# A graph layer with gathers and scatters: eight slots of gathered messages, paced edge loads, and a Pool write between indirect DMAs

## The chip, the cores and the metric

One Trainium2 chip; the kernel runs on one core. The metric is the device time of one execution in microseconds (us); lower is better. Engines are named as the profile names them: PE (matrix products; PEld is its weight load), DVE, ACT, POOL and SP. SP issues plain DMAs, POOL issues the indirect ones (a row per partition, addressed by a list of indices).

## What is computed

One layer of a graph network with a residual and a layer norm. There are N = 100,000 nodes of D = 256 values and 25,000 edges; each edge takes the message of node `dst` and adds it to node `src`. (The reference calls `src` the row and `dst` the column.)

```python
def mlp(h):
    return jax.nn.relu(h @ w1 + b1) @ w2 + b2
row, col = (edge_index[0], edge_index[1])        # src, dst
msgs = mlp(x[col])
agg = jax.ops.segment_sum(msgs, row, num_segments=x.shape[0])
gnn = mlp(x + agg)
x = _layernorm(x + gnn, axis=-1)
```

## The kernel before

The work falls into three parts, one after the other on each engine.

**The sort.** The edges are sorted by `src` on DVE (with transposes on PE), so that edges of one source lie side by side. From this come lists of indices: which `dst` an edge reads, which `x` row, and into which output row it goes (a row far outside for all edges but the last of a source, so that one write per source lands).

**The node part.** NG = 196 groups of 512 nodes. For each group PE runs both layers of the network in split float32 (three products each, L295 and L304, with the bias at L302), ACT copies the result to `ms` (a message, stored by SP to the DRAM tensor `messages`, L202), DVE adds x (L643) and takes the norm's sums, and the normalised rows `ys` are stored by SP (L211; L209 for the short last group). The norm's scaling of the four 256-column pieces of a group is shared: `AJ = 1` piece on ACT (L419), three on POOL (L256). Beside it POOL issues two indirect DMAs per group, which fetch the x rows of the edges (L244) and their `dst` (L237); SP stores the x rows to the DRAM tensor `sources`.

**The edge part.** EG = 49 groups of 512 edges, that is J = 4 indirect DMAs of 128 rows each per group. Called below, for edge group i:
- gather i: POOL's four indirect DMAs that read the messages of its edges into slot i mod ND of `md` (L285);
- transposes i: PE turns `md` and the x rows (L311), DVE scans along the edges of one source (L685), adds x (L698), and PE runs both layers again;
- y i: DVE adds the layer's result and x into `ys` slot i mod NY (L665);
- norm i: ACT scales it (four L451);
- scatter i: POOL's four indirect DMAs that write `ys` to the output rows (L276).

POOL runs its queue in order: for i = 0, 1, ...: scatter i - BEHIND (from i = BEHIND on), then gather i (while i < 49). Before, ND = 4 and BEHIND = 7. Gather i waits until transposes i - ND are done; scatter m waits for norm m; y m waits until scatter m - 4 has landed, since `ys` has NY = 4 slots. SP loads, for each edge group, the x rows (`xs<-sources`, L185, 512 KB) and a table that says which edges share a source (`same<-same_row`, L189, 256 KB); `load_edge` issues them all behind the last node store, as far as their slots are free.

The functions that the change touches, and what calls them:

Of the kernel before, what the change touches and what calls it, by code (L numbers as in the profile page):

```python
# [5 lines left out]
P = 128  # L6
ALU = mybir.AluOpType
# [4 lines left out]

J = 4
ROWS = J * P
AJ = 1


def gnn_kernel(nc, x, xt, src, dst, w1, w2, b1, b2, out):
    N, D = x.shape
# [22 lines left out]
    with ExitStack() as ctx:  # L42
# [10 lines left out]
        sources = nc.dram_tensor("sources", (EG, P, J, D), F32, kind="Internal").ap()  # L53
        same_row = nc.dram_tensor("same_row", (EP,), F32, kind="Internal").ap()

        NT, NX, NY, NV, NM, ND, NB = 6, 8, 4, 3, 4, 4, 3
        BEHIND = 7

        w1f, w2f = sb("w1f", [P, KD, D]), sb("w2f", [P, KD, D])
        w1h, w1l = sb("w1h", [P, KD, D], F32R), sb("w1l", [P, KD, D], F32R)  # L60
# [6 lines left out]
        eps = sb("eps", [P, 1])  # L67


        src_q, number = sb("src_q", [P, QE], I32), sb("number", [P, QE], I32)  # L70
# [21 lines left out]
        xg = sb("xg", [P, NB, J, D])  # L92


        md = sb("md", [P, ND, J, D])
        same = sb("same", [P, NM, ROWS])
        agg = xtt[:, 0:2]

        xt_ps = ps("xt_ps", [P, KD, ROWS])
        hid_ps = ps("hid_ps", [P, KD, ROWS])  # L100
# [40 lines left out]
        x_tail = x[(NG - 1) * ROWS:N, :].rearrange("(p j) d -> p j d", j=J)  # L141
        out_tail = out[(NG - 1) * ROWS:N, :].rearrange("(p j) d -> p j d", j=J)

        def uses(n, slot, slots):

            return len(range(slot, n, slots))

        @block.sync
        def _(sp):
            sp.wait_ge(s_pads, 1)  # L150
            sp.dma_start(src_q[0:Q, :], src.rearrange("(q r) -> q r", r=QE)).then_inc(s_list, 16)
            for tile, w in ((w1f, w1), (w2f, w2), (b1c, b1)):
                sp.dma_start(tile[:], w).then_inc(s_weights, 16)
            sp.dma_start(b2row[:], b2.rearrange("(a n) -> a n", a=1).broadcast_to([P, D])).then_inc(s_weights, 16)

            def load_node(s):
                if s >= NT:
                    sp.wait_ge(n_low, s - NT + 1)
                sp.dma_start(xtt[:, s % NT, :, :], xt[s]).then_inc(n_xt[s % NT], 16)
                if s >= NX:  # L160
                    sp.wait_ge(n_y, s - NX + 1)
                n = s % NX
                if s == NG - 1:
                    sp.dma_start(xs[0:TAIL, n, :, :], x_tail).then_inc(n_x[n], 16)
                else:
                    sp.dma_start(xs[:, n, :, :], x_groups[s]).then_inc(n_x[n], 16)

            for s in range(NT):
                load_node(s)
            sp.wait_ge(k_src, 1)  # L170
            sp.dma_start(prev_col[1:Q, :], src_qf[0:Q - 1, QE - 1:QE]).then_inc(k_cols, 16)
            sp.dma_start(next_col[0:Q - 1, :], src_qf[1:Q, 0:1]).then_inc(k_cols, 16)

            def load_edge(i):
                if i == 0:
                    for n in range(NB):
                        sp.wait_ge(p_stored[n], 16 * uses(EG, n, NB))
                    sp.wait_ge(s_same_out, 16)
                n = i % NX
                if i < NX:  # L180
                    last = max(g for g in range(NG) if g % NX == n)
                    sp.wait_ge(n_y, last + 1)
                else:
                    sp.wait_ge(e_y, i - NX + 1)
                sp.dma_start(xs[:, n, :, :], sources[i]).then_inc(e_source[n], 16)  # L185
                n = i % NM
                if i >= NM:
                    sp.wait_ge(e_scan, KD * (i - NM + 1))
                sp.dma_start(same[:, n, :], same_row[i * ROWS:(i + 1) * ROWS].rearrange("(a r) -> a r", a=1)  # L189
                             .broadcast_to([P, ROWS])).then_inc(e_same[n], 16)  # L190

            for s in range(NT, NG + 12):
                if s < NG:
                    load_node(s)
                if s == 17:
                    sp.wait_ge(k_same, 1)
                    sp.dma_start(same_row.rearrange("(q r) -> q r", r=QE), same_q[0:Q, :]).then_inc(s_same_out, 16)
                m = s - 9
                if 0 <= m < NG:
                    n = m % NV  # L200
                    sp.wait_ge(n_msg, m + 1)
                    sp.dma_start(msg_groups[m], ms[:, n, :, :]).then_inc(n_sent[n], 16)  # L202
                m = s - 10
                if 0 <= m < NG:
                    n = m % NY
                    sp.wait_ge(n_norm_a, m + 1)
                    sp.wait_ge(n_norm_p, m + 1)
                    if m == NG - 1:
                        sp.dma_start(out_tail, ys[0:TAIL, n, :, :]).then_inc(n_stored[n], 16)  # L209
                    else:  # L210
                        sp.dma_start(out_groups[m], ys[:, n, :, :]).then_inc(n_stored[n], 16)  # L211
                i = (s - 11) // 4
                if s >= 11 and (s - 11) % 4 == 0 and i < EG:
                    n = i % NB
                    sp.wait_ge(p_x[n], 16 * J * (i // NB + 1))
                    sp.dma_start(sources[i], xg[:, n, :, :]).then_inc(p_stored[n], 16)
            for i in range(EG):
                load_edge(i)

        @block.gpsimd  # L220
        def _(pool):
# [27 lines left out]
            for g in range(NG + 3):  # L249
                if g < ET:  # L250
                    fetch_source(g)
                m = g - 3
                if m >= 0:
                    pool.wait_ge(n_shift, m + 1)
                    for j in range(AJ, J):
                        last = pool.tensor_scalar(ys[:, m % NY, j, :], ys[:, m % NY, j, :], rstd[:, m % 3, j:j + 1],  # L256
                                                  shift[:, m % 3, j:j + 1], ALU.mult, ALU.add)
                    last.then_inc(n_norm_p, 1)
                if g < ET:
                    find_dst(g)  # L260

            pool.wait_ge(p_dst, 16 * ET)
            pool.wait_ge(s_indices, 2)
# [2 lines left out]
            for i in range(EG + BEHIND):  # L266
                m = i - BEHIND
                if m >= 0:
                    if m == 0:
                        for n in range(NY):  # L270
                            pool.wait_ge(n_stored[n], 16 * uses(NG, n, NY))
                    n = m % NY
                    pool.wait_ge(e_norm, m + 1)
                    for j in range(J):
                        t = m * J + j
                        pool.indirect_dma_start(  # L276
                            out, bass.IndirectOffsetOnAxis(ap=out_idx[:, t:t + 1], axis=0),
                            ys[:, n, j, :], None, bounds_check=N - 1, oob_is_err=False).then_inc(e_stored[n], 16)
                if i < EG:
                    n = i % ND  # L280
                    if i >= ND:
# [33 lines left out]
        def _(pe):  # L315
# [44 lines left out]
            for i in range(-2, EG + 1):  # L360
# [7 lines left out]
                if t < EG:  # L368
                    pe.wait_ge(e_md[t % ND], 16 * J * (t // ND + 1))
                    if t >= 1:  # L370
                        pe.wait_ge(e_scan, KD * t)
                    transposes(xt_ps, md, t % ND).then_inc(e_turned, 1)
                    pe.wait_ge(e_source[t % NX], 16 * (t // NX + 1))
                    if t >= 1:
                        pe.wait_ge(e_low, t)
                    transposes(hid2_ps, xs, t % NX).then_inc(e_turned_x, 1)
                m = i - 1
                if m >= 0:
                    pe.wait_ge(e_hl, m + 1)
# [7 lines left out]
        def _(act):  # L387
# [8 lines left out]
            for g in range(-2, NG + 3):  # L396
# [18 lines left out]
                m = g - 3  # L415
                if m >= 0:
                    act.wait_ge(n_shift, m + 1)
                    for j in range(AJ):
# [41 lines left out]
        def _(dve):  # L460
# [195 lines left out]
            for i in range(-2, EG + 3):  # L656
                m = i - 2
                if 0 <= m < EG:
                    n = m % NY
                    dve.wait_ge(e_layer2, m + 1)  # L660
                    if m < NY:
                        dve.wait_ge(n_stored[n], 16 * uses(NG, n, NY))
                    else:
                        dve.wait_ge(e_stored[n], 16 * J * (m // NY))
                    dve.tensor_tensor(ys[:, n, :, :], out_ps[:], xs[:, m % NX, :, :], ALU.add).then_inc(e_y, 1)  # L665
                k = i + 1
                if 0 <= k < EG:
                    dve.wait_ge(e_high, k + 1)
# [75 lines left out]
```

## Time and profile before

| | us |
|---|---|
| median of 3 runs | 1838.35 (1838.27 to 1838.91) |
| the profiled execution, its own time | 1837.94 |
| its span, first to last instruction | 1835.8 |

| stretch of the span | us | what |
|---|---|---|
| 0 to 95 | 95 | the sort |
| 95 to 1300 | 1205 | the node part |
| 1300 to 1355 | 55 | the edge part fills: from gather 0 to scatter 0 |
| 1355 to 1787 | 432 | scatters and gathers by turns |
| 1787 to 1836 | 49 | the last seven scatters and the end |

How to read it: the chain that ended last is PE for 68% and POOL for 13% of the span, with 9% "issue", which is time in which an engine waited for nothing that the profile shows. Those shares are over the whole span; the change touches the last 540 us, where the chain runs over POOL's indirect DMAs.

### The profile page before, as it was taken

Reading aid. Unit: us, or ns where it says so; the run is one execution under the profiler, and the core shown is the slowest. Engines: PE = TensorE matmul, PEld = TensorE weight load, DVE = VectorE, ACT = ScalarE, POOL = GpSimd, SP = SyncE. Lnnn points to the kernel's source line nnn. Section 1 sums busy time; section 2 is a strip of 40 time slices with the busy share of each in tenths; the row PEclk is TensorE's granted clock in tenths of the full one; section 3 lists DMA queues with packets and bytes.
Section 4 is the critical chain, followed back from the end, with each engine's and each line's share of the span. In section 5 each row is a group of like instructions: output and inputs, shape, how many; then the busy total and the mean of one; then the engine's idle time right before and its main releaser. Section 6 shows DMA issues by size and latency. Waiting matters only on the chain.

```text
span 1835.8 us, 31720 instructions
## 1 busy us (share of the span) xinstructions
PE 1625.6 (89%) x10618; PEld 1467.3 (80%) x10618; DVE 1578.7 (86%) x3634; ACT 1251.8 (68%) x1815; POOL 1260.7 (69%) x1387
## 2 busy tenths in 40 slices
PE   0299999999999999999999999999498878787874
PEld 0199999999999999999999999999387767676764
DVE  8889888888888888888888888888498888888884
ACT  0088888888888888888888888887255554545453
POOL 0067777777777777777777777777647777777775
PEclk9999999999999999999999999999699999999997
DMA  3099999999999999999999999997745555555531
GB/s 154 0 329 386 385 386 386 384 389 384 388 385 385 386 388 384 388 385 386 385 387 386 388 385 386 389 384 295 255 146 178 171 178 173 177 170 178 172 115 68
DMA packets 169530, 551.81 MB, mean 301 GB/s; under 512 B 31002, under 2 KB 31338, under 8 KB 169368
## 3 DMA queue, kind: packets, MB, share of 16 engines
q1 hardware_dynamic: 134872, 475.46, 69.0%
q0 software_dynamic: 34496, 74.32, 12.2%
q8 instruction: 85, 1.39, 0.3%
q14 instruction: 77, 0.63, 0.1%
HBM read 295.93 MB, written 256.64 MB: 301 GB/s over the span
## 4 chain that ended last, share of the span: by engine, by line
PE 68%; POOL 13%; issue 9%; DVE 6%; ACT 2%; DMA 1%; POOLq 0%; DVEq 0%
PE out_ps L304 31%; PE hid_ps L295 31%; POOL out_dram L276 7%; POOL md L285 6%; PE out_ps L302 5%; DVE keys L474 2%; DMA md<-messages,dst_idx 1%; DVE turned L474 1%; PE xt_ps L311 1%; DVE xtt L685 1%; ACT ys L451 1%; DVE hid_ps L698 0%; DVE stats L615 0%; DVE hl L691 0%; ACT hh L446 0%
## 5 line engine op out<-in xcount | busy, mean ns | idle before, releaser
L256 POOL TENSOR_SCALAR ys<-ys,rstd,shift 128x256 f32<-128x256 f32 x588 | 495.5, 851 | 238.9 <-DVE shift L626 238.9
L304 PE MATMUL out_ps<-w2h,hl 128*128 128x256 f32 x1960 | 555.1, 283 | 0.0
L304 PE MATMUL out_ps<-w2l,hh 128*128 128x256 f32 x1960 | 553.0, 282 | 0.0
L304 PE MATMUL out_ps<-w2h,hh 128*128 128x256 f32 x1960 | 551.2, 281 | 0.0
L295 PE MATMUL hid_ps<-xth,w1h 128*128 128x512 f32 x980 | 388.8, 397 | 2.9 <-DVE hl L691 2.9
L295 PE MATMUL hid_ps<-xtl,w1h 128*128 128x512 f32 x980 | 389.8, 398 | 0.0
L295 PE MATMUL hid_ps<-xth,w1l 128*128 128x512 f32 x980 | 388.8, 397 | 0.0
L304 PEld LDWEIGHTS out_ps<-w2h,hh 128*128 128x128 f32 x1960 | 370.0, 189 | 6.0
L304 PEld LDWEIGHTS out_ps<-w2h,hl 128*128 128x128 f32 x1960 | 370.6, 189 | 0.0
L304 PEld LDWEIGHTS out_ps<-w2l,hh 128*128 128x128 f32 x1960 | 369.0, 188 | 0.0
L406 ACT ACTIVATE hid_ps<-hid_ps,b1c 128x512 f32<-128x512 f32 x392 | 259.3, 662 | 150.3 <-PE hid_ps L295 150.3
L643 DVE TENSOR_TENSOR ys<-out_ps,xs 128x1024 f32<-128x1024 f32 x196 | 240.1, 1225 | 128.5 <-ACT ms L402 127.7
L615 DVE BATCH_NORM_STATS2 stats<-ys 128x6 f32<-128x256 f32 x980 | 342.5, 412 | 0.0
L244 POOL DMA_INDIRECT xg<-in_x_dram,read_idx x196 | 185.6, 947 | 151.8 <-DVE edge_idx L589 92.4
L302 PE MATMUL out_ps<-b2parts,ones 128*128 128x256 f32 x980 | 279.1, 285 | 5.8 <-DVE ys L665 3.3
L276 POOL DMA_INDIRECT out_dram<-ys,out_idx x196 | 195.6, 998 | 86.6 <-issue 59.6
L402 ACT COPY ms<-out_ps 128x1024 f32<-128x1024 f32 x196 | 198.9, 1015 | 74.1 <-PE out_ps L304 74.0
L520 DVE TENSOR_TENSOR xtl<-xtt,xth 128x1024 fp32r<-128x1024 f32 x196 | 240.2, 1226 | 0.3 <-PE hid_ps L295 0.3
L635 DVE TENSOR_TENSOR hl<-hid_ps,hh 128x1024 fp32r<-128x1024 f32 x196 | 233.6, 1192 | 1.1 <-ACT hh L414 0.9
L285 POOL DMA_INDIRECT md<-messages,dst_idx x196 | 187.9, 959 | 59.6 <-issue 58.2
L295 PEld LDWEIGHTS hid_ps<-xtl,w1h 128*128 128x128 f32 x980 | 185.1, 189 | 44.5
L237 POOL DMA_INDIRECT dst_idx<-in_dst_dram,edge_idx x196 | 193.8, 989 | 31.3 <-issue 30.8
(90 smaller groups left out, 2251.5 us busy)
## 6 DMA issues: line engine op xcount, KB each, us to landing
xtt<-in_xt_dram SPq DMA_DIRECT2D x196, 512.0 KB, 8.7
messages<-ms SPq DMA_DIRECT2D x196, 512.0 KB, 6.7
xs<-in_x_dram SPq DMA_DIRECT2D x195, 512.0 KB, 6.0
out_dram<-ys SPq DMA_DIRECT2D x195, 512.0 KB, 7.3
sources<-xg SPq DMA_DIRECT2D x49, 512.0 KB, 7.9
xs<-sources SPq DMA_DIRECT2D x49, 512.0 KB, 3.7
same<-same_row SPq DMA_DIRECT2D x49, 256.0 KB, 3.5
xg<-in_x_dram,read_idx POOLq DMA_INDIRECT x196
```

The costliest lines, as they stand in the source:

```text
L256: last = pool.tensor_scalar(ys[:, m % NY, j, :], ys[:, m % NY, j, :], rstd[:, m % 3, j:j + 1], shift[:, m % 3, j:j + 1], ALU.mult, ALU.add)
L276: pool.indirect_dma_start(out, bass.IndirectOffsetOnAxis(ap=out_idx[:, t:t + 1], axis=0), ys[:, n, j, :], None, bounds_check=N - 1, oob_is ...
L285: pool.indirect_dma_start(md[:, n, j, :], None, messages, bass.IndirectOffsetOnAxis(ap=dst_idx[:, t:t + 1], axis=0)).then_inc(e_md[n], 16)
L295: done = nc.tensor.matmul(to[:, m, :], w[:, k, m * P:(m + 1) * P], v[:, n, k, :], start=(at == 0), stop=(at == len(parts) - 1))
L302: nc.tensor.matmul(out_ps[:, j, :], ones[:], b2parts[:], start=True, stop=False)
L304: done = nc.tensor.matmul(out_ps[:, j, :], v[:, n, k, j * P:(j + 1) * P], w[:, k, :], start=False, stop=(at == len(parts) - 1))
L402: nc.scalar.copy(ms[:, m % NV, :, :], out_ps[:]).then_inc(n_msg, 1)
L406: nc.scalar.activation(node_hid_ps[g % 2][:, m, :], node_hid_ps[g % 2][:, m, :], ACT.Relu, bias=b1c[:, m:m + 1]).then_inc(n_relu, 1)
L520: dve.tensor_tensor(xtl[:, j % 2, :, :], xtt[:, j % NT, :, :], xth[:, j % 3, :, :].bitcast(F32), ALU.subtract).then_inc(n_low, 1)
L615: last = dve.bn_stats(stats[:, m % 2, j, :], ys[:, m % NY, j, :])
L635: dve.tensor_tensor(hl[:, k % 2, :, :], node_hid_ps[k % 2][:], hh[:, k % 2, :, :].bitcast(F32), ALU.subtract).then_inc(n_hl, 1)
L643: dve.tensor_tensor(ys[:, m % NY, :, :], out_ps[:], xs[:, m % NX, :, :], ALU.add).then_inc(n_y, 1)
```

## The change

Five things are done at once:

1. The gathered messages get ND = 8 slots in place of 4 (four of them in the tiles `xtt` 2 to 5 of the node part, which is why gather 4 waits for `n_low`), and BEHIND goes from 7 to 9, so scatter m now stands in front of gather m + 9.
2. `load_edge` is called for groups 0 to 2 inside the loop over the last node groups, and from group 3 on each load waits until gather i - 3 has landed.
3. The slots of the x rows are counted on from the node part (`slot_of`).
4. `AJ` goes: for the last two node groups ACT scales all four pieces (`by_scalar`) and POOL none.
5. In the edge part POOL writes one column of the tile `spacer` (`between`, a memset of 128x1) behind each of the 392 indirect DMAs, each time another column.

```diff
-        NT, NX, NY, NV, NM, ND, NB = 6, 8, 4, 3, 4, 4, 3
-        BEHIND = 7
+        NT, NX, NY, NV, NM, ND, NB = 6, 8, 4, 3, 4, 8, 3
+        BEHIND = 9
...
+        def md_of(i):
+
+            n = i % ND
+            return (md, n) if n < 4 else (more_md, n - 4)
...
+        def slot_of(i):
+
+            return (NG + i) % NX
+
+        def by_scalar(m):
+
+            return J if m >= NG - 2 else 1
...
             def load_edge(i):
                 if i == 0:
-                    for n in range(NB):
-                        sp.wait_ge(p_stored[n], 16 * uses(EG, n, NB))
                     sp.wait_ge(s_same_out, 16)
-                n = i % NX
+                if i >= 3:
+                    sp.wait_ge(e_md[(i - 3) % ND], 16 * J * ((i - 3) // ND + 1))
+                n = slot_of(i)
...
+                sp.wait_ge(p_stored[i % NB], 16 * (i // NB + 1))
...
+                if NG + 4 <= s < NG + 7:
+                    load_edge(s - NG - 4)
-            for i in range(EG):
+            for i in range(3, EG):
                 load_edge(i)
...
-                if m >= 0:
+                if 0 <= m < NG - 2:
                     pool.wait_ge(n_shift, m + 1)
-                    for j in range(AJ, J):
+                    for j in range(by_scalar(m), J):
...
+            def between():
+
+                written[0] += 1
+                pool.memset(spacer[:, written[0] - 1:written[0]], 0.0)
...
                             ys[:, n, j, :], None, bounds_check=N - 1, oob_is_err=False).then_inc(e_stored[n], 16)
+                        between()
...
                     if i >= ND:
                         pool.wait_ge(e_turned, i - ND + 1)
+                    elif i == 4:
+                        pool.wait_ge(n_low, NG)
                     for j in range(J):
                         t = i * J + j
                         pool.indirect_dma_start(
-                            md[:, n, j, :], None, messages,
+                            into[:, at, j, :], None, messages,
                             bass.IndirectOffsetOnAxis(ap=dst_idx[:, t:t + 1], axis=0)).then_inc(e_md[n], 16)
+                        between()
```

POOL's queue before, where the node part passes into the edge part (28 gathers in a row are the groups 0 to 6; x9 are the scalings of the last three node groups):

```order
L244 DMA xg<-in_x_dram,read_idx 128x256
L256 TENSOR_SCALAR ys<-ys,rstd,shift 128x256 x3
L237 DMA dst_idx<-in_dst_dram,edge_idx 128x1
L256 TENSOR_SCALAR ys<-ys,rstd,shift 128x256 x9
L285 DMA md<-messages,dst_idx 128x256 x28
L276 DMA out_dram<-ys,out_idx 100000x256 x4
```

The same place now, down to the first two gathers (L259, L271, L252 and L311 are the old L244, L256, L237 and L285):

```order
L259 DMA xg<-in_x_dram,read_idx 128x256
L271 TENSOR_SCALAR ys<-ys,rstd,shift 128x256 x3
L252 DMA dst_idx<-in_dst_dram,edge_idx 128x1
L271 TENSOR_SCALAR ys<-ys,rstd,shift 128x256 x3
L311 DMA md<-messages,dst_idx 128x256
L282 MEMSET spacer 128x1
```

Six scalings are gone from in front of gather 0, and each indirect DMA has a memset behind it; nine gathers (36 DMAs) now stand in front of scatter 0.

SP's queue before, at the end of the node part and with its waits (the last source store, the last node stores, then the edge loads):

```order
L216 DMA sources<-xg 128x1024 [waits p_x0]
L202 DMA messages<-ms 128x1024 [waits n_msg]
L211 DMA out_dram<-ys 128x1024 [waits n_norm_p,n_norm_a]
L209 DMA out_dram<-ys 40x1024 [waits n_norm_p,n_norm_a]
L185 DMA xs<-sources 128x1024 [waits s_same_out,p_stored2,n_y,p_stored1,p_stored0]
L189 DMA same<-same_row 128x512
L185 DMA xs<-sources 128x1024 [waits n_y]
```

The same queue now (L198 and L202 are the edge loads of before, L215 the message store, L224 and L222 the node stores):

```order
L198 DMA xs<-sources 128x1024 [waits p_stored2,n_y]
L202 DMA same<-same_row 128x512
L215 DMA messages<-ms 128x1024 [waits n_msg]
L224 DMA out_dram<-ys 128x1024 [waits n_norm_p,n_norm_a]
L229 DMA sources<-xg 128x1024 [waits p_x0]
L215 DMA messages<-ms 128x1024 [waits n_msg]
L224 DMA out_dram<-ys 128x1024 [waits n_norm_p,n_norm_a]
L222 DMA out_dram<-ys 40x1024 [waits n_norm_p,n_norm_a]
L198 DMA xs<-sources 128x1024 [waits p_stored0,n_y,e_md0]
```

The load of group 2 stands two message stores before the end, and that of group 3 now waits for gather 0 (`e_md0`), where nothing but free slots held it before.

## Rows read from the trace of the kernel before

**Rows 1.** Windows: us, busy PE, PEld, DVE, ACT, POOL; granted clock; DMA share; GB/s
```profile
1355.00:1787.00 432.00, 349.94 (x2372) 312.01 (x2370) 379.61 (x684) 229.94 (x381) 329.47 (x337) 0.98 0.54 169
```

**Rows 2.** Waits, 1355 to 1787 us: who for whom, us in total, times, longest
```profile
PE xt_ps L311 <- DMA md<-messages,dst_idx: 79.6, 40, 2.6
```

**Rows 3.** Timeline of POOL, scatter 4 and gather 9: start, us, what, idle before
```profile
1385.92 1.02 POOL L276 DMA_INDIRECT out_dram<-ys,out_idx  x1 [0.30 <-issue]
...
1391.14 0.99 POOL L285 DMA_INDIRECT md<-messages,dst_idx  x1 [0.30 <-issue]
1392.43 0.96 POOL L285 DMA_INDIRECT md<-messages,dst_idx  x1 [0.30 <-issue]
...
1396.20 1.02 POOL L276 DMA_INDIRECT out_dram<-ys,out_idx  x1 [0.30 <-issue]
```

**Rows 4.** Timeline of POOL, gather 0 (first, second and last DMA) and scatter 0
```profile
1300.08 0.98 POOL L285 DMA_INDIRECT md<-messages,dst_idx  x1
1301.37 0.95 POOL L285 DMA_INDIRECT md<-messages,dst_idx  x1 [0.30 <-issue]
...
1303.87 0.95 POOL L285 DMA_INDIRECT md<-messages,dst_idx  x1 [0.30 <-issue]
...
1355.12 1.02 POOL L276 DMA_INDIRECT out_dram<-ys,out_idx  x1 [20.28 <-ACT ys L451]
```

**Rows 5.** Timeline of SP: the last message store and the first edge load
```profile
1294.19 0.32 SPq L202 DMA_DIRECT2D messages<-ms  x1
...
1300.50 0.33 SPq L185 DMA_DIRECT2D xs<-sources  x1
```

**Rows 6.** DMA issues, 1280 to 1330 us: KB each, median us from issue to landing
```profile
messages<-ms SPq DMA_DIRECT2D x3, 512.0 KB, 2.6
```

**Rows 7.** Timeline of PE: transposes 0, and what ended the idle time before
```profile
1310.92 1.94 PE L311 MATMUL xt_ps<-ident,md 128*128 128x128 f32 x8 [17.80 <-DMA md<-messages,dst_idx]
```

**Rows 8.** Timeline of ACT: norm 0, norm 44 and norm 48
```profile
1352.11 2.08 ACT L451 ACTIVATE ys<-ys,shift,rstd 128x256 f32<-128x256 f32 x4
...
1799.19 2.08 ACT L451 ACTIVATE ys<-ys,shift,rstd 128x256 f32<-128x256 f32 x4
...
1819.07 2.08 ACT L451 ACTIVATE ys<-ys,shift,rstd 128x256 f32<-128x256 f32 x4 [0.44 <-DVE shift L626]
```

**Rows 9.** Timeline of DVE: y 3 and y 4, then y 44, y 45 and y 48
```profile
1366.79 1.21 DVE L665 TENSOR_TENSOR ys<-out_ps,xs 128x1024 f32<-128x1024 f32 x1
...
1375.74 1.21 DVE L665 TENSOR_TENSOR ys<-out_ps,xs 128x1024 f32<-128x1024 f32 x1
...
1785.67 1.21 DVE L665 TENSOR_TENSOR ys<-out_ps,xs 128x1024 f32<-128x1024 f32 x1
1795.97 1.21 DVE L665 TENSOR_TENSOR ys<-out_ps,xs 128x1024 f32<-128x1024 f32 x1
...
1814.83 1.22 DVE L665 TENSOR_TENSOR ys<-out_ps,xs 128x1024 f32<-128x1024 f32 x1 [3.27 <-PE out_ps L304]
```

**Rows 10.** Timeline of POOL: the first DMAs of gather 48 and of scatter 48
```profile
1781.86 0.98 POOL L285 DMA_INDIRECT md<-messages,dst_idx  x1 [0.30 <-issue]
...
1824.82 0.98 POOL L276 DMA_INDIRECT out_dram<-ys,out_idx  x1 [0.31 <-issue]
```

**Rows 11.** Chain that ended last: last DMA of gather 48, of scatter 47, to landing
```profile
1785.66 2.80 DMA md<-messages,dst_idx
...
1823.53 2.36 DMA out_dram<-ys,out_idx
```

**Rows 12.** Timeline of POOL, start of the program: memsets one behind the other
```profile
0.25 0.10 POOL L734 MEMSET const-float32-0.0<- 128x1 f32 x1 [0.25 <-issue]
0.28 0.10 POOL L734 MEMSET const-float32-1.0<- 128x1 f32 x1
```

**Rows 13.** Groups by line: busy and mean ns, then idle us just before, releaser
```profile
L237 POOL DMA_INDIRECT dst_idx<-in_dst_dram,edge_idx x196 | 193.8, 989 | 31.3 <-issue 30.8
```

More of the change, by code:

```diff
@@ L14 @@
 ROWS = J * P
-AJ = 1
 def gnn_kernel(nc, x, xt, src, dst, w1, w2, b1, b2, out):
@@ L66, in gnn_kernel @@
         ident = sb("ident", [P, P])
-        eps = sb("eps", [P, 1])
+        eps, spacer = sb("eps", [P, 1]), sb("spacer", [P, 2 * ET])
         src_q, number = sb("src_q", [P, QE], I32), sb("number", [P, QE], I32)
@@ L92, in gnn_kernel @@
         xg = sb("xg", [P, NB, J, D])
-        md = sb("md", [P, ND, J, D])
+        md = sb("md", [P, 4, J, D])
         same = sb("same", [P, NM, ROWS])
         agg = xtt[:, 0:2]
+        more_md = xtt[:, 2:6].rearrange("p n k r -> p n (k r)").rearrange("p n (j d) -> p n j d", d=D)
+        def md_of(i):
+            n = i % ND
+            return (md, n) if n < 4 else (more_md, n - 4)
         xt_ps = ps("xt_ps", [P, KD, ROWS])
@@ L175, in load_edge @@
                 if i == 0:
-                    for n in range(NB):
-                        sp.wait_ge(p_stored[n], 16 * uses(EG, n, NB))
                     sp.wait_ge(s_same_out, 16)
-                n = i % NX
+                if i >= 3:
+                    sp.wait_ge(e_md[(i - 3) % ND], 16 * J * ((i - 3) // ND + 1))
+                n = slot_of(i)
                 if i < NX:
-                    last = max(g for g in range(NG) if g % NX == n)
-                    sp.wait_ge(n_y, last + 1)
+                    sp.wait_ge(n_y, NG - NX + i + 1)
                 else:
                     sp.wait_ge(e_y, i - NX + 1)
+                sp.wait_ge(p_stored[i % NB], 16 * (i // NB + 1))
                 sp.dma_start(xs[:, n, :, :], sources[i]).then_inc(e_source[n], 16)
@@ L206, in _ @@
                     sp.wait_ge(n_norm_a, m + 1)
-                    sp.wait_ge(n_norm_p, m + 1)
+                    sp.wait_ge(n_norm_p, min(m + 1, NG - 2))
                     if m == NG - 1:
@@ L260, in _ @@
                     find_dst(g)
+            written = [0]
+            def between():
+                written[0] += 1
+                pool.memset(spacer[:, written[0] - 1:written[0]], 0.0)
             pool.wait_ge(p_dst, 16 * ET)
@@ L278, in _ @@
                             ys[:, n, j, :], None, bounds_check=N - 1, oob_is_err=False).then_inc(e_stored[n], 16)
+                        between()
                 if i < EG:
                     n = i % ND
+                    into, at = md_of(i)
                     if i >= ND:
                         pool.wait_ge(e_turned, i - ND + 1)
+                    elif i == 4:
+                        pool.wait_ge(n_low, NG)
                     for j in range(J):
@@ L371, in _ @@
                         pe.wait_ge(e_scan, KD * t)
-                    transposes(xt_ps, md, t % ND).then_inc(e_turned, 1)
-                    pe.wait_ge(e_source[t % NX], 16 * (t // NX + 1))
+                    transposes(xt_ps, *md_of(t)).then_inc(e_turned, 1)
+                    pe.wait_ge(e_source[slot_of(t)], 16 * (t // NX + 1))
                     if t >= 1:
                         pe.wait_ge(e_low, t)
-                    transposes(hid2_ps, xs, t % NX).then_inc(e_turned_x, 1)
+                    transposes(hid2_ps, xs, slot_of(t)).then_inc(e_turned_x, 1)
                 m = i - 1
@@ L417, in _ @@
                     act.wait_ge(n_shift, m + 1)
-                    for j in range(AJ):
+                    for j in range(by_scalar(m)):
                         last = nc.scalar.activation(ys[:, m % NY, j, :], ys[:, m % NY, j, :], ACT.Identity,
@@ L664, in _ @@
                         dve.wait_ge(e_stored[n], 16 * J * (m // NY))
-                    dve.tensor_tensor(ys[:, n, :, :], out_ps[:], xs[:, m % NX, :, :], ALU.add).then_inc(e_y, 1)
+                    dve.tensor_tensor(ys[:, n, :, :], out_ps[:], xs[:, slot_of(m), :, :], ALU.add).then_inc(e_y, 1)
                 k = i + 1
```

## The prediction, made before the changed kernel ran

> **What bounds the kernel now.** I read the page first, then the windows, POOL's timeline, the waits and the chain, for the edge part alone; the node part keeps its work but for the last two groups.
>
> While scatters and gathers alternate, POOL shows 329 of 432 us busy, DVE 380 and PE 350 [rows 1], so by busy shares POOL is third. The timeline says otherwise: POOL's DMAs stand 0.30 us apart with "issue" as the reason, that is with no wait, and scatter plus gather come round every 1396.20 - 1385.92 = 10.28 us [rows 3]. PE waits in nearly every group for the gather [rows 2]. So POOL is full: eight DMAs of about 0.98 us and eight gaps of 0.30. The others could go faster: early on, when gathers lie ready, y 3 and y 4 are 8.95 us apart [rows 9]. The reader is to see that a gap without a wait belongs to the busy time.
>
> Before that POOL stands still for 20.28 us in front of scatter 0, which waits for norm 0 [rows 4]. So the end of the kernel is: the time of scatter 0, plus 42 pairs of 10.28 us, plus a tail.
>
> **The change, part by part.** Sums are made against the profiled execution (1837.94, span 1835.8); it lies 0.4 us below the median of the runs, which I neglect.
>
> *Start.* Gather 0 starts at 1300.08 behind POOL's scalings [rows 4]. Without those it waits for the last message store, issued at 1294.19, which takes about 2.6 to land [rows 5, 6]: 1296.8. From norm 0's end (1352.11 + 2.08 = 1354.19) to scatter 0 (1355.12) a release costs 0.9 [rows 4, 8], so gather 0 starts at 1297.7. ACT's six extra pieces cost nothing: half a microsecond each by its four in 2.08 [rows 8], and ACT has no edge work until transposes 0 are scanned.
>
> *Paced loads.* Transposes 0 start at 1310.92 [rows 7], 7.05 after the last DMA of gather 0 (1303.87). In a quiet stretch this takes 2.80 [rows 11]. Between lies a burst of edge loads from 1300.50 on [rows 5], 512 and 256 KB each, which are now either done earlier or held until gather i - 3 has landed. So transposes 0 start at 1297.7 + 3.8 (three gathers' distance) + 2.85 = 1304.3, or 6.6 us earlier. From there to scatter 0 is PE, DVE and ACT work that the change leaves alone: 1355.12 - 1310.92 = 44.2. Scatter 0 moves to 1348.5.
>
> *Two more gathers ahead of scatter 0.* 36 gathers of 1.25 (1301.37 to 1303.87 is two of them [rows 4]) take 45 us and end at 1342.7: the idle 20.3 shrinks to about 6, and 40 pairs are left behind scatter 0, not 42. That takes 2 x 10.28 = 20.6 off.
>
> *What is late next: the tail.* Before, scatter 48 starts 1824.82 - 1781.86 = 43.0 after gather 48 [rows 10], with seven groups of scatters behind the last gather; now there are nine. By POOL alone that is 5.2 for gather 48 and eight groups at 4 x 1.29 = 5.16: 46.5. But `ys` still has four slots, and scatter m - 4 is now issued two pairs later relative to gather m, so y 44 waits for scatter 40. That begins 5.2 after gather 48, its fourth DMA 3.9 later, landing 2.4 after that [rows 11]: 11.5, against 1785.67 - 1781.86 = 3.8 before. y 45 follows one DVE round later (8.95) at 20.5, y 48 after 1814.83 - 1795.97 = 18.9 at 39.4, norm 48 ends 4.2 + 2.1 later [rows 8, 9]. Norm 44 ends 13.5 + 2.1 after y 44 [rows 8, 9], so scatter 44 can start 28.0 after gather 48, and scatter 48 four groups later at 48.7. I take 49: 6 us back. In the middle the same wait costs nothing: y m is free about 1 us after gather m + 5 starts, and norm m ends some 17 later, while scatter m's turn comes 36 after that gather.
>
> Without the memsets: -6.6 - 20.6 + 6 = **-21 us**.
>
> *The memsets.* 392 of them; 36 fall into POOL's idle time in front of scatter 0, some 16 into the tail's wait. About 340 are paid. No row shows a memset behind an indirect DMA, so I bound it. From below: memsets of one column start 0.03 us apart [rows 12], so the work of one is 0.03. A DMA that follows another operation is longer: 0.98 behind a scaling against 0.95 behind its like (1300.08 and 1301.37 [rows 4]), 0.99 and 1.02 for the first after a change of direction [rows 3]. If only the 0.03 counts, and every DMA then behaves as in a run of its kind (gathers 1.25, scatters 1.29 apart), a pair takes 4 x 1.284 + 4 x 1.323 = 10.43, 0.15 more. If each DMA is as long as the first after another operation (0.04 more), it takes 10.74, 0.46 more. I take the middle, 0.30 a pair or 0.038 a DMA, because a one-column write is smaller than what stands ahead in either row: 340 x 0.038 = **+13 us**.
>
> The rows of the memsets also show a duration of 0.10 each. The Trainium skill ("Perfetto Trace Analysis", GPSIMD Engine Instruction) says to time this engine by the distance of starts, since the reported end includes the acknowledged write. By its rule the sum stays at +13; by the 0.10 it would be the second rival below.
>
> In all -21 + 13 = -8: 1837.9 - 8 = **1830 us**, and 1823 to 1836 between the two prices of a pair.
>
> **Rivals.**
>
> *The gap closes.* Behind a scaling, the indirect DMA of L237 starts after 30.8 / 196 = 0.16 us, not 0.30 [rows 13]. If the 0.30 is something that one indirect DMA does to the next, a memset placed between could run inside it: 0.03 + 0.16 + 0.98 = 1.17 in place of 1.25, 0.08 x 340 = 26 us less than now, hence 1837.9 - 21 - 26 = 1791. If it only hides inside the gap, 1817. I put this case at 1804. For it: the shorter gap in nearly all of 196 instances. Against: the scaling before it takes time itself, and the gap's length is the same 0.30 in both directions, like a fixed piece of the DMA's own handling.
>
> *The memset costs more than its work (slower).* If it takes its shown 0.10 on top of the longer DMA (0.04), less 0.015 that the changes of direction cost now, that is 0.125 x 340 = 42: 1837.9 - 21 + 42 = 1859. If the 0.30 stays behind each DMA and 0.16 is added ahead of the next (0.30 + 0.10 + 0.16 + 0.98 = 1.54), it is 0.28 a DMA, +95, 1912. It decides from 21 / 340 = 0.062 us a DMA. For it: an operation between two others has never been free on POOL in these rows. Against: 0.03 between starts.
>
> *The slots give less.* The tail's wait for the four `ys` slots could take more than 6 us, or gather 0 could be delayed as before, by stores in place of loads. With 11 of the 21 lost and the memsets at +13: 1841. Against: each term has its own row.
>
> **How the numbers follow.** Forecast case 0.35, the gap closes 0.25, the memset costs more 0.27, the slots give less 0.10, anything else 0.03. A measurement of this kernel can tell about 0.2%, 3.7 us, from no change. The forecast case is faster but for its upper edge (0.29 faster, 0.06 same); the closing gap is faster; the dear memset is slower, but for prices close to 0.062 (0.05 same, 0.22 slower); the last rival falls on all three sides. Together faster 0.58, same 0.14, slower 0.28. The range runs from 1800, half of the closing gap's gain, to 1862, just over the first price of the dear memset; the far ends (1791, 1912) are the 2 in 10 left out.
>
> **What would show it.** Right: gather 0 near 1297.7, transposes 0 near 1304, an idle time of about 6 us in front of scatter 0, which starts near 1348; a pair of 10.4 to 10.7; DVE waiting for `out_dram<-ys` in front of the y of each group; scatter 48 some 49 us after gather 48. Wrong: a pair below 10.28 (the gap closes: look at the idle time in front of each indirect DMA) or above 10.8 (the memset is dear), or scatter 0 not before 1352 (the loads were not what delayed gather 0).

## The result and the profile after

| | before | after |
|---|---|---|
| median, us | 1838.31 (1837.43 to 1838.91) | 1814.65 (1813.83 to 1817.12) |
| profiled execution: its time | 1837.94 | 1815.05 |
| its span | 1835.8 | 1813.1 |

The ratio is 0.9875, with the interval [0.9862, 0.9887]: 23.7 us less, where 8 were forecast.

POOL's timeline after, in the places of [rows 3], [rows 4] and [rows 10] (start, us, what, idle before and its releaser): gather 0, the end of gather 8 with scatter 0, scatter 6 to scatter 7, gather 48, the first DMAs of scatters 44 and 48, and the last DMA.

```profile
1290.75 0.98 POOL L311 DMA_INDIRECT md<-messages,dst_idx  x1 [7.75 <-issue]
1291.71 0.12 POOL L282 MEMSET spacer<- 128x1 f32 x1
1292.03 0.95 POOL L311 DMA_INDIRECT md<-messages,dst_idx  x1 [0.19 <-issue]
1292.98 0.12 POOL L282 MEMSET spacer<- 128x1 f32 x1
1293.29 0.95 POOL L311 DMA_INDIRECT md<-messages,dst_idx  x1 [0.19 <-issue]
...
1335.49 0.11 POOL L282 MEMSET spacer<- 128x1 f32 x1
1342.16 1.02 POOL L298 DMA_INDIRECT out_dram<-ys,out_idx  x1 [6.55 <-ACT ys L478]
...
1403.86 1.03 POOL L298 DMA_INDIRECT out_dram<-ys,out_idx  x1 [0.19 <-issue]
...
1414.15 1.03 POOL L298 DMA_INDIRECT out_dram<-ys,out_idx  x1 [0.19 <-issue]
...
1748.67 0.99 POOL L311 DMA_INDIRECT md<-messages,dst_idx  x1 [0.19 <-issue]
...
1775.14 0.98 POOL L298 DMA_INDIRECT out_dram<-ys,out_idx  x1 [0.89 <-ACT ys L478]
...
1797.47 0.98 POOL L298 DMA_INDIRECT out_dram<-ys,out_idx  x1 [0.19 <-issue]
...
1801.34 0.98 POOL L298 DMA_INDIRECT out_dram<-ys,out_idx  x1 [0.19 <-issue]
```

The reader is to see four things.

- Idle time in front of scatter 0 is 6.55 us where it was 20.28 [rows 4].
- A pair (a scatter and a gather) still takes 1414.15 - 1403.86 = 10.29 us, as in [rows 3], with eight writes in it: a write starts where the DMA ends, shows 0.12, and 0.19 later the next DMA starts. That is the old 0.30 with a write inside.
- Scatter 48 starts 48.80 us after gather 48 (43.0 before).
- From the start of the last DMA to the end of the span it is 1813.1 - 1801.34 = 11.8 us, where before it was 7.1, from the last DMA below. The one long record of POOL in that time is a DRAIN at its end: 4.31 us before, 8.89 after (the views leave it out, the traces have it). This is the "drain" of the expectations.

```profile
1828.68 0.98 POOL L276 DMA_INDIRECT out_dram<-ys,out_idx  x1 [0.30 <-issue]
```

SP's last message store and PE's transposes 0, against [rows 5] and [rows 7]:

```profile
1287.27 0.32 SPq L215 DMA_DIRECT2D messages<-ms  x1
```

```profile
1297.96 1.94 PE L338 MATMUL xt_ps<-ident,md 128*128 128x128 f32 x8 [11.77 <-DMA md<-messages,dst_idx]
```

Gather 0 starts 1290.75 - 1287.27 = 3.5 us after the last message store, and transposes 0 start 3.4 us after the last DMA of gather 0 (1294.54), not 7.05. From transposes 0 to scatter 0 it is 44.2 us, as before. But the store itself stands at 1287.27, not 1294.19: 6.9 us are gained before the edge part begins, in a part that the prediction left alone.

Two stretches of that node part before, in windows with the columns of [rows 1]: 300 us of its middle, and its last group.

```profile
600.00:900.00 300.00, 300.00 (x1958) 272.95 (x1957) 265.00 (x638) 245.17 (x342) 218.65 (x246) 1.00 1.01 386
1288.00:1294.00 6.00, 3.58 (x28) 3.40 (x28) 3.20 (x11) 1.88 (x4) 1.63 (x3) 1.00 0.52 214
```

The same after:

```profile
600.00:900.00 300.00, 299.90 (x1970) 272.69 (x1969) 266.39 (x640) 246.45 (x345) 220.20 (x248) 1.00 1.02 388
1281.00:1287.00 6.00, 5.06 (x28) 4.89 (x28) 1.96 (x10) 1.67 (x3) 1.63 (x3) 0.72 0.95 382
```

In the middle PE is busy throughout in both, at the full clock, yet 1970 matrix products are on record where 1958 were. DVE's rows of y in the node part tell it without counting: from the first to the last but one of 196 groups it is 98.16 to 1288.17 before and 97.34 to 1279.76 after, that is 6.134 and 6.095 us a group, some 0.04 us less. In the last group it goes the other way: PE was granted 0.72 of its clock, and the last two y are 7.51 us apart, not 6.03.

What waits in the middle after, in pairs 7 to 39 (who for whom: us, times, longest):

```profile
ACT std L484 <- DVE mv L646: 99.8, 34, 3.5
PEld hid_ps L338 <- issue: 58.6, 28, 4.3
PE hid_ps L338 <- DVE xtl L698: 52.5, 25, 4.1
DVE ys L692 <- DMA out_dram<-ys,out_idx: 34.1, 29, 3.1
```

These are the four longest. PE's wait for gathered messages [rows 2] is nowhere in the list any more; DVE's wait for a landed scatter, which the list of before does not have, is.

### The profile page after: what moved, and what is told of

Read it like the earlier page. It is cut to its first block, busy times and chain, and to the rows that moved or that the text cites. A ratio compares the mean times of both kernels' runs of the same rounds, so it can differ in the third digit from the quotient of the medians.

```text
span 1813.1 us, 32159 instructions
## 1 busy us (share of the span) xinstructions
PE 1625.0 (90%) x10618; PEld 1472.4 (81%) x10618; DVE 1578.1 (87%) x3634; ACT 1257.4 (69%) x1821; POOL 1302.7 (72%) x1773
## 4 chain that ended last, share of the span: by engine, by line
PE 69%; POOL 16%; DVE 6%; issue 5%; DMA 2%; ACT 1%; POOLq 0%; DVEq 0%
PE out_ps L331 32%; PE hid_ps L322 31%; POOL out_dram L298 8%; PE out_ps L329 5%; POOL md L311 4%; POOL xtt L311 3%; DVE keys L501 2%; POOL spacer L282 2%; DMA out_dram<-ys,out_idx 1%; ACT ys L478 1%; DVE turned L501 1%; DVE xtl L698 0%; DVE xtt L712 0%; PE hid_ps L338 0%; ACT hh L473 0%
## 5 line engine op out<-in xcount | busy, mean ns | idle before, releaser
L271 POOL TENSOR_SCALAR ys<-ys,rstd,shift 128x256 f32<-128x256 f32 x582 | 492.6, 854 | 225.9 <-DVE shift L653 225.9
L331 PEld LDWEIGHTS out_ps<-w2h,hh 128*128 128x128 f32 x1960 | 374.4, 191 | 4.8
L331 PEld LDWEIGHTS out_ps<-w2h,hl 128*128 128x128 f32 x1960 | 374.5, 191 | 0.0
L331 PEld LDWEIGHTS out_ps<-w2l,hh 128*128 128x128 f32 x1960 | 373.7, 191 | 0.0
L259 POOL DMA_INDIRECT xg<-in_x_dram,read_idx x196 | 185.6, 947 | 151.0 <-DVE edge_idx L616 91.6
L252 POOL DMA_INDIRECT dst_idx<-in_dst_dram,edge_idx x196 | 193.8, 989 | 31.0 <-issue 30.7
L322 PEld LDWEIGHTS hid_ps<-xth,w1h 128*128 128x128 f32 x980 | 185.4, 189 | 37.4 <-issue 3.1
```

The source lines that it names most:

```text
L252: pool.indirect_dma_start(dst_idx[:, t:t + 1], None, dst, bass.IndirectOffsetOnAxis(ap=edge_idx[:, t:t + 1], axis=0)).then_inc(p_dst, 16)
L322: done = nc.tensor.matmul(to[:, m, :], w[:, k, m * P:(m + 1) * P], v[:, n, k, :], start=(at == 0), stop=(at == len(parts) - 1))
L331: done = nc.tensor.matmul(out_ps[:, j, :], v[:, n, k, j * P:(j + 1) * P], w[:, k, :], start=False, stop=(at == len(parts) - 1))
```

## The experiments

Twelve kernels ran. All ratios are to the kernel before, on the same chip.

| kernel | us | ratio [interval] |
|---|---|---|
| e1: after, no writes | 1814.29 | 0.9874 [0.9857, 0.9890] |
| e2: before, with the tile `spacer` | 1829.36 | 0.9953 [0.9937, 0.9970] |
| e3: before, with tile and writes | 1828.77 | 0.9954 [0.9938, 0.9971] |
| e4: after, wide writes | 1880.51 | 1.0234 [1.0217, 1.0251] |
| e5: e1, loads in a burst | 1818.79 | 0.9899 [0.9883, 0.9916] |
| e6: e1, 4 slots, BEHIND 7 | 1824.53 | 0.9930 [0.9913, 0.9946] |
| e7: e1, BEHIND 7 | 1828.52 | 0.9951 [0.9934, 0.9967] |
| e8: e1, BEHIND 10 | 1813.91 | 0.9870 [0.9854, 0.9886] |
| e9: e1, 4 slots, BEHIND 9 | 1812.37 | 0.9856 [0.9841, 0.9871] |
| e10: e9, six slots of results | 1812.12 | 0.9857 [0.9842, 0.9872] |
| e11: e9, eight slots of results, BEHIND 10 | 1807.93 | 0.9836 [0.9822, 0.9849] |
| e12: e9, eight semaphores | 1814.26 | 0.9869 [0.9854, 0.9884] |

### Do the writes cost anything, and what does their tile do?

**e1.** The tile stays, the writes go.

```diff
-                pool.memset(spacer[:, written[0] - 1:written[0]], 0.0)
```

> The changed kernel without the 392 one-column writes; the tile stays allocated, all else as changed. Theory (the write lies inside the 0.30 us that stand behind each indirect DMA anyway, but makes POOL's drain at the end longer, 8.9 us against 4.3): pairs stay at 10.28 us, gathers 1.25 apart with a gap of 0.30, the drain falls to 4.3 and the time to 1810. Rival (the writes save time, each gap would be longer without them now): pairs above 10.4, time above 1818. Rival (the drain is long for another reason, such as the 36 scatters behind the last gather): drain 8.9, time 1814 to 1815.

1814.29 against 1814.65: the writes cost nothing that can be told. A pair of e1, its first two DMAs and the first of the next pair:

```profile
1412.99 1.02 POOL L297 DMA_INDIRECT out_dram<-ys,out_idx  x1 [0.30 <-issue]
1414.32 1.00 POOL L297 DMA_INDIRECT out_dram<-ys,out_idx  x1 [0.30 <-issue]
...
1423.27 1.02 POOL L297 DMA_INDIRECT out_dram<-ys,out_idx  x1 [0.30 <-issue]
```

10.28, with gaps of 0.30. The end of the span stayed 11.7 us after the start of the last DMA, so the writes aren't what lengthens it, and the 1810 us that were expected without them did not come.

**e2** adds the tile alone to the kernel before; it is never touched, but later tiles lie 1568 bytes per partition further on.

```diff
-        eps = sb("eps", [P, 1])
+        eps, spacer = sb("eps", [P, 1]), sb("spacer", [P, 2 * ET])
```

> The kernel before with the tile spacer allocated (1568 bytes a partition) and never touched, so that every tile behind it lies elsewhere in SBUF. Theory (the node part is 0.044 us a group faster in the changed kernel because of where its tiles lie): node groups 6.09 us apart in place of 6.13, time near 1830. Rival (the node part's pace comes from the slots of the x rows or from the code of the queues): 6.13, time 1838.

8.5 us less, by a tile that nothing reads or writes. Its middle of the node part, its last message store and its gather 0:

```profile
600.00:900.00 300.00, 299.97 (x1974) 273.23 (x1973) 266.89 (x645) 246.51 (x346) 221.08 (x248) 1.00 1.02 388
```

```profile
1285.10 0.32 SPq L202 DMA_DIRECT2D messages<-ms  x1
```

```profile
1291.00 0.99 POOL L285 DMA_INDIRECT md<-messages,dst_idx  x1
```

Gather 0 starts 9.1 us earlier than before [rows 4]. From the first to the last y of the node part it is 97.26 to 1285.11, where before it was 98.16 to 1294.20: 6.092 us a group against 6.134, or 8.2 us over the 195 steps. So where the tiles lie is worth 8.5 us in all. Which of the moved tiles it is, and why, stays open. The changed kernel did not run without its tile; that its node part gains for the same reason is taken from its equal pace (6.095).

**e3** adds the 392 writes to e2, so the kernel before with writes alone.

```diff
+                pool.memset(spacer[:, written[0] - 1:written[0]], 0.0)
...
+                        between()
```

> The kernel before with the tile and the 392 one-column writes, and no other part of the change. Theory (writes hidden in the gaps): pairs 10.28, the node part as with the tile alone, the drain at the end 8.9 us, so 4 to 5 us above the kernel with the tile alone (near 1834). As the prediction had it: pairs 10.43 to 10.74, 6 to 19 us on top of that.

1828.77 against 1829.36: nothing again, with the writes in the old order too. Neither the longer end that was expected here (7.15 us after the last DMA's start, as before) nor the 6 to 19 us of the prediction came.

**e4** makes the write 256 columns wide, into four dead tiles of the sort by turns, with the semaphore that this needs.

```diff
-                pool.memset(spacer[:, written[0] - 1:written[0]], 0.0)
+                wide = (keys[:, 0, :], keys[:, 1, :], turned[:, 0, :], turned[:, 1, :])
+                if written[0] > 4:
+                    pool.wait_ge(e_wide, written[0] - 4)
+                pool.memset(wide[written[0] % 4], 0.0).then_inc(e_wide, 1)
```

> The changed kernel with each write made 256 columns wide (into tiles of the sort that are dead by then, four by turns, with a semaphore that holds a write until the fourth before it is done). A 256-column write showed 0.31 us, a one-column write 0.12. If the write and what follows it are one chain (write, then 0.19 to the next DMA's start), the gap grows from 0.30 to 0.50: 0.2 x 340 = 65 us more, time near 1880. If the write runs beside the DMA's own handling and only its excess over the gap counts, 0.31 against 0.30 is nothing: time near 1815, gaps 0.30 to 0.32.

Two gathers of it:

```profile
1410.70 0.96 POOL L314 DMA_INDIRECT xtt<-messages,dst_idx  x1 [0.16 <-issue]
1411.65 0.33 POOL L285 MEMSET turned<- 128x256 f32 x1
1412.15 0.95 POOL L314 DMA_INDIRECT xtt<-messages,dst_idx  x1 [0.17 <-issue]
```

Starts are 1.45 apart, not 1.25. The gap is 0.33 + 0.17 = 0.50, and 0.20 x 340 = 68 us more were to come: 1880.5 - 1814.3 = 66. The write starts where the DMA ends, so its wait for a semaphore adds nothing ahead of it. DMA, write and next DMA are thus a chain: the wide write does not run beside a DMA, and a one-column write (0.12 + 0.19) takes no more than the gap had anyway.

### Which part of the change is worth what?

**e5** issues all edge loads behind the node stores, as before.

```diff
-                if i >= 3:
-                    sp.wait_ge(e_md[(i - 3) % ND], 16 * J * ((i - 3) // ND + 1))
...
-                if NG + 4 <= s < NG + 7:
-                    load_edge(s - NG - 4)
-            for i in range(3, EG):
+            for i in range(EG):
```

> The changed kernel without the writes and with the edge loads issued as before: all behind the last node store, held by free slots alone. Theory (the burst delayed gather 0): transposes 0 start about 7 us after the last DMA of gather 0 in place of 3.4, scatter 0 and all behind it 4 us later, and the granted clock in the last node group is 1.00 again, not 0.72, which gives 1.5 us back: 1816 to 1817. Rival (the loads were not what delayed gather 0): transposes 0 after 3.4 us, time 1813.

4.5 us more than e1, where 2 to 3 were expected, though the two intervals overlap; the profiled executions, which the rows come from, are 2.2 us apart (1815.63 and 1813.48). Its last message store, the first and last DMA of its gather 0, and its transposes 0:

```profile
1284.86 0.32 SPq L213 DMA_DIRECT2D messages<-ms  x1
```

```profile
1288.33 0.98 POOL L306 DMA_INDIRECT md<-messages,dst_idx  x1 [6.20 <-issue]
...
1292.11 0.95 POOL L306 DMA_INDIRECT md<-messages,dst_idx  x1 [0.30 <-issue]
```

```profile
1299.33 1.94 PE L333 MATMUL xt_ps<-ident,md 128*128 128x128 f32 x8 [15.54 <-DMA md<-messages,dst_idx]
```

The wait for gather 0 is back: 7.2 us after its last DMA, where the paced loads leave 3.4 and the kernel before had 7.05. So it was the burst of loads that held up gather 0.

But the loads that were moved forward have a price of their own. Here, without them, the last message store goes out at 1284.86 and gather 0 starts at 1288.33; after, it was 1287.27 and 1290.75, since the last node group took 7.5 us. In three of the kernels below (e7, e11, e12) the last node group took 6.0 us with early loads too, but there the last message store needed 3.8 to 4.8 us to land, not 2.6. Either way gather 0 starts at 1289.6 to 1291.4 in the ten profiles with early loads, and the 3.8 us saved behind gather 0 shrink to about 2.

**e7** takes the scatters back to seven groups behind, **e6** the slots to four as well.

```diff
-        BEHIND = 9
+        BEHIND = 7
```

```diff
-        NT, NX, NY, NV, NM, ND, NB = 6, 8, 4, 3, 4, 8, 3
-        BEHIND = 9
+        NT, NX, NY, NV, NM, ND, NB = 6, 8, 4, 3, 4, 4, 3
+        BEHIND = 7
```

> The changed kernel without the writes, with eight slots but BEHIND = 7. Theory (the number of gathers ahead of scatter 0 counts, not the slots): as with four slots and BEHIND = 7, but for the drain. If the drain follows the slots (eight semaphores on the gathers) it stays at 8.9 us and the time is 1829; if it follows the scatters behind the last gather, it is 4.3 and the time 1824. Rival (slots alone give the gain): 1814.

> The changed kernel without the writes and with four slots and BEHIND = 7 as before; paced loads and the shift of the last scalings stay. Theory (two pairs of 10.28 us lie behind scatter 0 again, 6 us of tail come back): 20.6 - 6 = 14.6 later, less 4.6 if the drain returns to 4.3 us with fewer slots: 1824 or 1829. Rival (the gain came from the start, not from the depth): 1815 to 1818.

The distance of nine is worth 1828.5 - 1814.3 = 14.2 us (predicted: 20.6 less the tail's 6). At a distance of seven, eight slots are 4.0 us slower than four. Their last DMAs show why; e7 (span 1826.4), then e6 (span 1822.8):

```profile
1814.63 0.98 POOL L297 DMA_INDIRECT out_dram<-ys,out_idx  x1 [0.30 <-issue]
```

```profile
1815.69 0.98 POOL L297 DMA_INDIRECT out_dram<-ys,out_idx  x1 [0.30 <-issue]
```

The version with eight slots starts its last DMA a microsecond earlier and ends 3.6 us later: 11.8 us from there to the end against 7.1. So the parts of the change, in the order before, e2, e6, e7, e1, after: tile -8.5 (forecast: nothing), paced loads with the scalings on ACT -4.8 (forecast: -6.6; no run parts the two), eight slots +4.0 (nothing), BEHIND 9 -14.2 (-14.6), writes +0.4 (+13).

**e8** sets the scatters one group further behind.

```diff
-        BEHIND = 9
+        BEHIND = 10
```

> The changed kernel without the writes and with BEHIND = 10. Theory: 40 gathers end about 1.5 us before norm 0 lets scatter 0 go, so POOL hardly idles; one pair less behind scatter 0 is 10.3 less, and the tail grows by one group of scatters, 5.2: 5 us faster, 1809. Rival (y m now waits one pair longer for scatter m - 4, and that wait holds up the tail): no gain, 1814 or more.

5 us were expected, none came. In its timeline the first DMAs of scatters 0, 44, 45 and 47:

```profile
1341.61 1.02 POOL L297 DMA_INDIRECT out_dram<-ys,out_idx  x1 [0.83 <-issue]
...
1772.85 0.98 POOL L297 DMA_INDIRECT out_dram<-ys,out_idx  x1 [4.11 <-ACT ys L477]
...
1779.02 0.98 POOL L297 DMA_INDIRECT out_dram<-ys,out_idx  x1 [1.33 <-ACT ys L477]
...
1791.22 0.98 POOL L297 DMA_INDIRECT out_dram<-ys,out_idx  x1 [2.19 <-ACT ys L477]
```

The idle time is nearly gone from in front of scatter 0 and has come back in the tail, where scatters wait for their norms. That suggested the four slots of `ys`, which tie y m to scatter m - 4.

### What limits now: slots of messages, slots of results, and the end

**e9** has four slots of messages with nine groups of distance.

```diff
-        NT, NX, NY, NV, NM, ND, NB = 6, 8, 4, 3, 4, 8, 3
+        NT, NX, NY, NV, NM, ND, NB = 6, 8, 4, 3, 4, 4, 3
```

> The changed kernel without its writes, with four slots of gathered messages in place of eight, but scatters still nine groups behind (BEHIND = 9). Theory: the gain comes from the distance alone; gather i must wait for transposes i - 4, and in the version with eight slots those were done ahead of every gather (transposes 5 at 1337, gather 9 at 1346), so four slots do: pairs 10.28, scatter 0 at 1341 to 1342, scatter 48 about 49 us behind gather 48, and POOL's end after the last indirect DMA back from 11.7 to about 7.1 us, hence 1814.3 - 4.6 = 1809.7. Rival: the slots are needed, gathers wait for transposes, and scatter 0 or the pairs come later: 1814 to 1829.

1812.37: not slower than with eight slots, with 1.9 of the 4.6 us that were expected back. The first DMA of its scatter 0 and its last one:

```profile
1342.90 1.02 POOL L297 DMA_INDIRECT out_dram<-ys,out_idx  x1 [7.45 <-ACT ys L475]
...
1802.89 0.98 POOL L297 DMA_INDIRECT out_dram<-ys,out_idx  x1 [0.30 <-issue]
```

No gather waits for a slot; the end takes 1810.7 - 1802.89 = 7.8 us. Against e1, scatter 0 comes 1.9 us later, pairs and tail together take 1 us more, and the end is 0.7 longer than the 7.1 of before; why is not shown. The eight slots were not needed for the distance.

**e12** differs from e9 in that the gathers count up eight semaphores by turns; the slots stay four.

```diff
-        BEHIND = 9
+        BEHIND, NS = 9, 8
...
-        e_md = [sem(f"e_md{n}") for n in range(ND)]
+        e_md = [sem(f"e_md{n}") for n in range(NS)]
```

> Four slots of messages and BEHIND = 9, but the gathers count up eight semaphores by turns in place of four. It tells what the longer end of POOL follows. If it follows the semaphores, the end takes 11.7 us after the last indirect DMA and the time is 1814.3; if it follows the tiles that are written or the slots, 7.1 us and 1809.7, as with four semaphores.

1814.26, and its last DMA (span 1812.2) shows that the long end is back, 11.8 us:

```profile
1800.44 0.99 POOL L297 DMA_INDIRECT out_dram<-ys,out_idx  x1 [0.30 <-issue]
```

So the end follows the number of semaphores that the indirect DMAs of the edge part count up: with eight in all 7.1 to 7.2 us (before, e2, e3, e6) and 7.8 (e9), with ten 11.4 (e10), with twelve 11.7 to 11.8 (after, e1, e4, e5, e7, e11, e12) and 12.1 (e8). The growth lies in POOL's last DRAIN (4.97 us in e9, 8.89 in e12); what it does in that time the trace doesn't show, nor do these runs separate those semaphores from the number in the whole program. The time grew by less than the end, 1.9 us for 4.0: the last DMA of e12 starts 2.4 us earlier than that of e9, 1.4 of it already at scatter 0, for a reason that no run shows.

**e10** gives the results of the edge part six slots, two of them in freed tiles, and **e11** eight, with ten groups of distance.

```diff
+        def ys_of(m):
+
+            n = m % EY
+            return (ys, n) if n < NY else (more_md, n - NY)
...
-                        dve.wait_ge(e_stored[n], 16 * J * (m // NY))
+                        dve.wait_ge(e_stored[n], 16 * J * (m // EY))
```

> As the version with four slots of messages and BEHIND = 9, with six slots for the results of the edge part (two of them in the freed tiles xtt 2 and 3) in place of four. Theory: in the tail it is the wait of y m for scatter m - 4 that costs; with scatter m - 6 it is gone, POOL's DMAs follow one another without idle time, and scatter 48 starts 46.5 us after gather 48, not 48.8: 2.3 us less, 1807.4. If the long end follows the count of semaphores that indirect DMAs count up (ten here, eight before, twelve after), it gives part of it back: 1809 to 1812. Rival: the norms' own chain sets the tail, and nothing changes: 1809.7.

> Four slots of messages, eight slots for the results of the edge part, BEHIND = 10. With the four slots of results BEHIND = 10 brought nothing (1813.9 against 1814.3). Theory: that was the wait for scatter m - 4 once more; with eight slots the tenth gather takes the place of idle time in front of scatter 0, one pair less stands behind it, and POOL has no idle time in the tail: scatter 48 at 1342 + 39 x 10.28 + 9 x 5.16 = 1789, against 1796: 1807 with the long end, 1802.5 with the short one. Rival: the results' slots weren't the limit: 1809.7 or more.

In e10 scatter 48 starts 1793.13 - 1746.76 = 46.4 us after gather 48, as expected without the wait. Its last DMA starts 5.9 us earlier than that of e9 (1797.00), but its end is 3.6 us longer, and the median over its executions is that of e9. In e11, the last DMA of gather 9 with scatter 0, the first DMAs of gather 48 and of scatter 48, and the last:

```profile
1339.23 0.95 POOL L314 DMA_INDIRECT md<-messages,dst_idx  x1 [0.30 <-issue]
1340.48 1.03 POOL L303 DMA_INDIRECT out_dram<-ys,out_idx  x1 [0.30 <-issue]
...
1736.86 0.99 POOL L314 DMA_INDIRECT md<-messages,dst_idx  x1 [0.30 <-issue]
...
1788.46 0.99 POOL L303 DMA_INDIRECT out_dram<-ys,out_idx  x1 [0.30 <-issue]
...
1792.33 0.99 POOL L303 DMA_INDIRECT out_dram<-ys,out_idx  x1 [0.30 <-issue]
```

Scatter 48 starts at 1788.5 (1789 expected), 51.6 us or ten groups of 5.16 after gather 48, and in front of scatter 0 there is the ordinary 0.30. Between gather 0 and the last DMA POOL has no idle time left but the gaps. At 1807.93 us it is faster than both kernels: its interval [0.9822, 0.9849] lies below that of after. It has no writes.

## Why the prediction was wrong, point by point

The forecast was 8 us less, and 23.7 came.

**Start: the waits as forecast, the gain only in part.** Gather 0 was to start 3.5 us after the last message store, and did. The time from that store to transposes 0 was to fall by 6.6 us; it fell from 16.7 to 10.7, by 6.0. e5 shows the burst of loads as the cause of the old wait. But the sum took the loads that are "done earlier" as free, and they were not: against e2, whose node part has the pace of after, the last message store goes out 2.2 us later (1287.27, not 1285.10), and transposes 0 start only 3.3 us earlier (1297.96, not 1301.30). By runs the step is worth 4.8 us (e2 to e6).

**Two more gathers ahead of scatter 0, and the tail: as forecast, the number of the tail in part by luck.** Idle time 6.55 us (about 6), scatter 48 at 48.80 after gather 48 (48.7). e7 against e1 measures both together: 14.2 us, predicted 14.6. The wait of y 44 for scatter 40 is in the trace (DVE, y 44, at 1760.14, 11.5 us after gather 48 starts, as forecast):

```profile
1760.14 1.22 DVE L692 TENSOR_TENSOR ys<-out_ps,xs 128x1024 f32<-128x1024 f32 x1 [1.24 <-DMA out_dram<-ys,out_idx]
```

e10 shows that the wait cost 2.4 us of the tail's 5.8 (48.8 against 46.4). The other 3.4 are POOL's own two groups, 10.3 us, less the 6.9 us of idle time that the tail of before had. Two errors cancel in the 48.7: scatter 44 started 26.5 us after gather 48, not 28.0, and behind it scatters 45 and 47 waited 1.24 and 0.86 us for their norms, where the sum had them follow at once.

**The memsets: this step failed.** "I take the middle, 0.30 a pair or 0.038 a DMA", +13 us. The runs show nothing of it: e1 against after 0.4 us, e3 against e2 -0.6, pairs of 10.28 to 10.30 with and without. The bounds came from memsets that follow one another and from DMAs that were longer behind another operation. Neither holds in the gap: the second gather DMA is 0.95 us long with a memset ahead of it, as it was with a DMA ahead of it, and the write runs inside the 0.30. That was the mechanism of the first rival in its weaker form ("if it only hides inside the gap, 1817"), which I had let in only as one end of that case. The stronger form fell: the gap stayed 0.30. (Two slips there decide nothing: 0.08 x 340 is 27, not 26, and half of that rival's gain leads to 1804, not to the 1800 at the end of the range.)

The Trainium skill ("Perfetto Trace Analysis", GPSIMD Engine Instruction) says to time this engine by the distance of starts, and the prediction took the 0.03 us between two memsets by it. In this trace the distances tell the cost: the DMAs of e4 start 0.20 us further apart. The shown durations do so as well here, 0.33 where 0.12 fits. But the 0.03 between two memsets was not the distance that mattered: what counts is that from DMA to DMA, with and without the write.

**Two terms that were not in the sum.** The prediction said that the node part keeps its work, and it has no word on the tile of the writes; that tile alone, by where it puts others, gave 8.5 us (e2). And it took the end after the last DMA as fixed; with four more semaphores for the gathers it grew by 4.6 us (e6 to e7; e12 shows that it is the semaphores). The sum without the memsets was 1817. With the 6.9 us net that the node part gained (the tile's gain less the slower last group), the 4.6 lost at the end, and a wait between store and transposes 0.6 us longer than its term, it gives 1815.3; the profiled execution took 1815.05. That the bare sum of 1817, which is also the weaker rival's number, lies so near is luck: the two missing terms largely cancel.

## What to carry to other kernels

A gap that every DMA on a queue shows can be room, here for a write of 0.12 us but not for one of 0.33: ask what a small operation there would do to the distance of the starts before pricing it by rows where the queue is full. When a queue is the bound, look for the idle time in front of its first dependent step and fill it, then look at once for the next wait (here the four slots of results), since the same idle time can come back at the far end, as in e8. And run a change with its new tiles, slots and semaphores alone: here an untouched tile gave 8.5 us, and four extra semaphores made the end 4 us longer.

## What was unexpected of the hardware

- An untouched tile of 1568 bytes per partition made a group of the PE-bound node part 0.7% shorter (6.134 us before, 6.092 in e2), with PE busy throughout and at full clock in both. The cause is open.
- From the start of the last indirect DMA to the end it took 7.1 to 7.8 us with eight semaphores counted up by the edge part's indirect DMAs, and 11.4 to 12.1 with ten or twelve. The step is not in proportion.
- In 7 of the 10 profiles with early edge loads the last node group ran at a granted clock of 0.72 to 0.73 and took 7.4 to 7.5 us; in the other three (e7, e11, e12) and in the four without early loads it was 1.00 and 6.0. One microsecond of it, after:

```profile
1283.00:1284.00 1.00, 1.00 (x6) 1.00 (x6) 0.03 (x1) 0.30 (x1) 0.00 (x0) 0.50 0.92 371
```

A granted clock of 0.50 is the lower level, 1.2 GHz. It followed a wait of PE of some 2.5 us for DVE, but the kernel before has that wait too, at a clock of 1.00. The early loads, then, don't settle it, nor does the DMA share (1.00 and 1.02 in e11 and e12, 0.95 after), and what does is open.
